# A graph layer moved to the transposed layout, with unrolled loops in the layer before it

**Trace summary.** One profiled execution on the slowest core, in us unless ns is written; L12 is line 12 of the kernel. 1 busy time (PEld: TensorE's weight loads), 2 busy tenths in 40 slices (PEclk: granted clock), 3 DMA queues, 4 the chain that ended last, 5 costly groups with the idle time before them and its releaser, 6 DMA issues. The chain is left out here.

```text
span 3048.3 us, 51750 instructions
## 1 busy us (share of the span) xinstructions
PE 2818.0 (92%) x16632; PEld 2582.5 (85%) x16632; DVE 2233.3 (73%) x4486; ACT 1638.7 (54%) x3111; POOL 1719.2 (56%) x1235
## 2 busy tenths in 40 slices
PE   4999988999999996999999989999999899999997
PEld 3777777888888885799999978999999789899996
DVE  7898866766677763677777755777777557878887
ACT  4767746666666662244444444555556345555554
POOL 4555524333333330088888842777778317777776
PEclk9999999999999998999999999999999899999999
DMA  4544450222222222333333322333334313333333
GB/s 154 165 155 151 162 167 32 88 88 85 66 82 88 88 88 90 93 102 112 124 123 111 104 73 61 96 108 117 100 100 128 102 58 94 106 98 114 110 97 102
DMA packets 169667, 318.62 MB, mean 105 GB/s; under 512 B 13984, under 2 KB 115744, under 8 KB 162848
## 3 DMA queue, kind: packets, MB, share of 16 engines
q1 hardware_dynamic: 169504, 316.53, 32.6%
HBM read 278.99 MB, written 37.49 MB: 104 GB/s over the span
## 5 line engine op out<-in xcount | busy, mean ns | idle before, releaser
L1991 POOL TENSOR_TENSOR wts_lo<-ring,wts_hi 128x768 fp32r<-128x768 f32 (+1 forms) x351 | 631.5, 1800 | 310.8 <-ACT wts_hi L1302 310.6
L1999 POOL TENSOR_TENSOR ring<-ring,top_m 128x768 f32<-128x768 f32 (+1 forms) x321 | 595.5, 1856 | 271.0 <-ACT top_m L1291 271.0
L961 PE MATMUL ps<-wts_hi,values 128*128 128x384 f32 (+1 forms) x1404 | 486.6, 347 | 34.3 <-POOL wts_lo L1991 31.4
L926 PE MATMUL ps<-q_hi,keys 128*128 128x384 f32 (+1 forms) x1404 | 475.7, 339 | 41.8 <-ACT ring L1271 15.7
L963 PE MATMUL ps<-wts_lo,values 128*128 128x384 f32 (+1 forms) x1404 | 466.5, 332 | 0.0
L965 PE MATMUL ps<-wts_hi,values 128*128 128x384 f32 (+1 forms) x1404 | 466.3, 332 | 0.0
L927 PE MATMUL ps<-q_lo,keys 128*128 128x384 f32 (+1 forms) x1404 | 462.6, 329 | 0.0
L928 PE MATMUL ps<-q_hi,keys 128*128 128x384 f32 (+1 forms) x1404 | 462.4, 329 | 0.0
L1302 ACT ACTIVATE wts_hi<-ring 128x768 fp32r<-128x768 f32 (+1 forms) x351 | 287.2, 818 | 325.2 <-PE ps L965 315.5
L1967 POOL TENSOR_TENSOR row<-row,s_right 128x512 f32<-128x512 f32 (+1 forms) x182 | 221.1, 1221 | 322.3 <-ACT row L1158 321.1
L1743 DVE TENSOR_TENSOR ps<-ps,ring 128x384 f32<-128x384 f32 (+1 forms) x648 | 354.9, 548 | 56.3 <-ACT ring L1271 22.7
(11 more groups left out here) (178 smaller groups left out, 6231.0 us busy)
## 6 DMA issues: line engine op xcount, KB each, us to landing
adj_ring<-in_adj_t SPq DMA_DIRECT2D x312, 384.0 KB, 3.0
row_in<-in_adj SPq DMA_DIRECT2D x52, 1024.0 KB, 5.6
row_in<-in_adj SPq DMA_DIRECT2D x52, 640.0 KB, 6.4
adj_ring<-in_adj_t_end SPq DMA_DIRECT2D x39, 256.0 KB, 3.1
ring<-ht_mid SPq DMA_DIRECT2D x24, 384.0 KB, 6.2
ht_g<-ht_mid SPq DMA_DIRECT2D x24, 384.0 KB, 4.2
x_mid<-new_x SPq DMA_DIRECT2D x52, 128.0 KB, 2.0
ht_mid<-new_ht SPq DMA_DIRECT2D x52, 128.0 KB, 1.8
```

The lines of the kernel that those rows point to most:

```text
L926: pe.matmul(bank, keys[:, i, 0, of_j], q_hi[:, i, 0:GW[g]], start=(i == 0), stop=False)
L961: pe.matmul(bank, values[:, jb, 0, of_d], hi[:, u, 0:wide], start=(jb == 0), stop=False, skip_group_check=True)
L1991: nc.gpsimd.tensor_tensor(wts_lo[:, t % 2, :, 0:wide], slot_of(t), wts_hi[:, t % 2, :, 0:wide].bitcast(F32), ALU.subtract)\
L1999: nc.gpsimd.tensor_tensor(slot_of(t), slot_of(t), top_m[:, None, 0:GW[g]].broadcast_to((P, 2, GW[g])), ALU.subtract).then_inc(s["subbed"], 1)
```

**Starting point.**

- time, median of 3 runs: 3049.47 us (3046.65 to 3050.2)
- profiled execution: 3050.05 us, span 3048.3 us
- busy, whole span: PE 2818.0 us (92%), DVE 2233.3 (73%), ACT 1638.7 (54%), POOL 1719.2 (56%)
- mean granted TensorE clock: 0.988 of full speed
- layer 1, stretch of its blocks: about 520 to 1215 us of the span
- TensorE's wait for staged features at the start of layer 2: 16.9 us (ps L892 on the transfer ring<-ht_mid)
- ScalarE's table loads: 1 in the span, 1283 ns

**Computes.**

```python
def gnn1(x, adj_a, adj_b, ...):                 # layer 1; adj_a and adj_b are the same matrix here
    type_sum_a = adj_a @ x
    type_sum_b = adj_b @ x
    attn_a = sigmoid(concatenate([type_sum_a, x], axis=1) @ Wa.T + ba)
    attn_b = sigmoid(concatenate([type_sum_b, x], axis=1) @ Wb.T + bb)
    h = x @ W_sa
    s_left = h @ a_sa[0, :Hd]
    s_right = h @ a_sa[0, Hd:]
    scores = s_left[:, None] + s_right[None, :]
    e = where(adj_a != 0, exp(-leaky_relu(scores, 0.01)), 0.0)
    attn = e / (sum(e, axis=1, keepdims=True) + 1e-05)
    x_a = attn @ h
    x_b = adj_b @ (x @ W_gcnb) + b_gcnb
    return sigmoid(attn_a * x_a + attn_b * x_b)
h = maximum(layernorm(x), 0); x = x + gnn0(h, adj)   # ((adj + normalised mask) @ h) / its row sums
h = maximum(layernorm(x), 0); x = x + gnn1(h, adj, adj, ...)
h = maximum(layernorm(x), 0); x = x + gnn2(h, adj, adj, ...)   # softmax attention, adj added to the scores
h = maximum(layernorm(x), 0); x = x + gnn3(h, adj, ...)        # two attention layers weighted by adj
```

**Modification.** Layer 1 takes the layout of layers 2 to 4: groups of three destination blocks, pairs of source blocks, and the adjacency matrix that is already turned. TensorE no longer turns adjacency or attention. ScalarE rounds the adjacency pair (adj_hi), makes the leaky value with Prelu, once for each source block with that block's column as bias, and the exponential, which goes to PSUM. VectorE masks the exponential twice, into the rounded attention (att_hi) and the whole one (att), and adds up the whole one for the row sums. GpSimd makes both remainders (adj_lo, att_lo). The work after the sums (mix, gates, tanh, normalisation) is spread over the steps of the next group, and that of the last group over the preparation of layer 2, whose inputs have buffers of their own. Layer 0's loop is written out in full.

```diff
 def blocks(engine, slot):
-    pairs = NB // 2
-    for k in range(2):
-        slot(0, k)
-    with engine.Fori(1, pairs - 1) as half:
-        for k in range(2):
-            slot(half, k)
-    for k in range(2):
-        slot(pairs - 1, k)
...
+            for p in range(PAIRS):
+                g, step = divmod(p, STEPS)
+                t = p + 3
+                if ADJ_RING_1 <= t < PAIRS:
+                    sp.wait_ge(first["att"], t - ADJ_RING_1 + 1)
+                    sp.wait_ge(first["adj_lo"], t - ADJ_RING_1 + 1)
+                    load_adj_1(t)
+                if step == 0 and g >= 2:
+                    store_1(g - 2)
+                if step == 2 and g >= 1:
+                    load_base_1(g - 1)
+                if p == 0:
+                    sp.wait_ge(first["prep_mm"], NB)
+                    load_weights(2)
+                if step == 3 and g == GROUPS - 1:
+                    sp.wait_ge(first["stored"], 32 * (GROUPS - 2))
+                    for staging in range(GROUPS - 2):
+                        stage_ht(2, staging)
+            store_1(GROUPS - 2)
+            load_base_1(GROUPS - 1)
+            sp.wait_ge(first["logit"], 2 * PAIRS)
+            stage_ht(2, GROUPS - 2)
+            sp.wait_ge(first["mix_mm"], NB)
+            sp.wait_ge(first["mix_read"], NB)
+            at_col = query_at(2)
+            sp.dma_start(weights[:, :, at_col:at_col + D], w_q.rearrange(rows_of, p=P)).then_inc(layers[2]["wq_in"], 16)
...
+            def prep_1(g):
+                for i, b0 in enumerate(PIECES[:4]):
+                    if b0 == blocks_to(g):
+                        pe.wait_ge(first["ht_piece"][i], 16)
+                wait_past(pe, first["left_out"], g)
                 for i in range(DC):
-                    pe.matmul(prep_b_ps[k][:, 0:D + 1], ht_in[k][:, i, :], sa_cols[:, i, :], start=(i == 0),
+                    mm = pe.matmul(split(left_ps[:, 0:GW[g]], g), left_cols[:, i, :], ht_1[:, blocks_of(g), i, :],
+                                   start=(i == 0), stop=(i == DC - 1))
+                mm.then_inc(first["left_mm"], 1)
+                for b in range(blocks_to(g), blocks_to(g) + GB[g]):
+                    wait_past(pe, first["prep_lo"], b - 3)
+                    for i in range(DC):
+                        mm = pe.matmul(ps[:, b % 4, 0:D + 3], ht_1[:, b, i, :], sa_cols[:, i, :], start=(i == 0),
+                                       stop=(i == DC - 1))
...
+            def multiply_1(banks, vals, hi, lo, p, done):
+                g, step = divmod(p, STEPS)
+                wide = GW[g]
+                for u in range(2):
+                    jb = 2 * step + u
+                    for o in range(DC):
+                        bank = banks[:, o, 0:wide]
+                        of_d = slice(o * P, (o + 1) * P)
+                        pe.matmul(bank, vals[:, jb, 0, of_d], hi[:, p % 2, u, 0:wide], start=(jb == 0), stop=False,
+                                  skip_group_check=True)
+                        pe.matmul(bank, vals[:, jb, 0, of_d], lo[:, p % 2, u, 0:wide], start=False, stop=False,
+                                  skip_group_check=True)
+                        mm = pe.matmul(bank, vals[:, jb, 1, of_d], hi[:, p % 2, u, 0:wide], start=False,
+                                       stop=(jb == NB - 1), skip_group_check=True)
+                mm.then_inc(done, 1)
...
+            def mix(g, k):
...
+                pe.wait_ge(first["type_out"], g + 1)
+                for i in range(DC):
+                    pe.matmul(bank[:, 0:D + 2], type_t[:, i, of_k], mix_cols[:, i, :], start=(i == 0),
                               stop=(i == DC - 1))
+                pe.wait_ge(first["sum_out"], g + 1)
+                pe.matmul(bank[:, D + 2:D + 4], att_sum[:, of_k], ones[:, 0:2], start=True, stop=True)\
...
-            def turn_step(half, k, g):
-                if g < NCH:
-                    turn(s, row_in[k], stream(half, k, g, GSTEPS, 3), g,
-                         lambda: wait_adj(pe, s, half, k, g))
-                else:
-                    turn(s, row[k], stream(half, k, g, GSTEPS, 3), g - NCH,
-                         lambda: pe.wait_ge(s["ready"], NCH * (2 * half + k) + g - NCH + 1))
-            def layer1(half, k):
-                b = 2 * half + k
-                wait_past(pe, s["sums_read"], b - 1 + s["block0"])
-                for g in range(GSTEPS):
-                    if after := chunk_after(half, k, g, GSTEPS, AHEAD):
-                        turn_step(*after)
-                    if g < NCH:
-                        multiply(s, sum_ps[k], values, stream(half, k, g, GSTEPS, 3), g)
-                    else:
-                        multiply(s, score_ps[k], values2, stream(half, k, g, GSTEPS, 3), g - NCH)
-                    if not (isinstance(half, int) and b == 0):
-                        if g == 3:
-                            turn_ts(*previous(half, k))
...
+            for p in range(PAIRS):
+                g, step = divmod(p, STEPS)
+                if step == 0:
+                    wait_past(pe, first["type_out"], g)
+                pe.wait_ge(first["adj_lo"], p + 1)
+                multiply_1(type_ps, values, adj_hi, adj_lo, p, first["type_mm"])
+                if step == 0:
+                    wait_past(pe, first["att_out"], g)
+                pe.wait_ge(first["att_lo"], p + 1)
+                multiply_1(att_ps, values2, att_hi, att_lo, p, first["att_mm"])
+                if g >= 1:
+                    if step < GB[g - 1]:
+                        mix(g - 1, step)
+                    if 0 <= step - 4 < GB[g - 1]:
+                        turn_att(g - 1, step - 4)
+                    if 0 <= step - 9 < GB[g - 1]:
+                        turn_h_1(g - 1, step - 9)
...
                     prep(n, g)
+                    if n == 2 and g in ONE_TAIL_PE:
+                        for k in range(GB[last]):
+                            ONE_TAIL_PE[g](last, k)
...
-            def positive_part(half, k, c):
-                b = 2 * half + k
-                if c == 0:
-                    act.wait_ge(s["left_here"], b + 1)
-                wait_past(act, s["turned"], GSTEPS * (b - 2) + NCH + c + 1)
-                act.activation(row[k][:, cols(c, width(c))], s_right[:, cols(c, width(c))], ACT.Relu,
-                               bias=st(k, 26), scale=99.0).then_inc(s["raw_done"], 1)
-            def exponential(half, k, c):
-                b = 2 * half + k
-                act.wait_ge(s["arg_done"], NCH * b + c + 1)
-                act.activation(row[k][:, cols(c, width(c))], row[k][:, cols(c, width(c))], ACT.Exp,
-                               bias=st(k, 27), scale=-0.01).then_inc(s["exp_done"], 1)
...
+            def leaky_logit(t):
+                g, step = divmod(t, STEPS)
+                wait_past(act, first["exp_done"], t - 1)
+                for u in range(2):
+                    jb = 2 * step + u
+                    act.activation(logit[:, t % 2, u, 0:GW[g]], left_row[:, cols_of(g)], ACT.Prelu,
+                                   bias=right_col[:, jb:jb + 1], alpha=0.01).then_inc(first["logit"], 1)
+            def exponential_1(t):
+                wide = GW[t // STEPS]
+                act.wait_ge(first["logit"], 2 * t + 2)
+                wait_past(act, first["att"], t)
+                act.activation(exp_ps[:, :, 0:wide], logit[:, t % 2, :, 0:wide], ACT.Exp, scale=-1.0)\
+                   .then_inc(first["exp_done"], 1)
+            def adj_hi_part(t):
+                wide = GW[t // STEPS]
+                act.wait_ge(first["adj_in"][t % ADJ_RING_1], 16 * (t // ADJ_RING_1 + 1))
+                wait_past(act, first["type_mm"], t - 1)
+                act.activation(adj_hi[:, t % 2, :, 0:wide], adj_1[:, t % ADJ_RING_1, :, 0:wide], ACT.Copy)\
+                   .then_inc(first["adj_hi"], 1)
...
+            for p in range(-3, PAIRS):
+                g, step = divmod(p, STEPS)
+                if p > 0 and step == 0:
+                    att_copy(g - 1)
+                    sum_copy_1(g - 1)
+                if 0 <= p + 1 < PAIRS:
+                    adj_hi_part(p + 1)
+                if p + 3 < PAIRS:
+                    leaky_logit(p + 3)
+                if 0 <= p + 2 < PAIRS:
+                    exponential_1(p + 2)
+                if p >= 0 and step == STEPS - 1:
+                    type_copy(g)
+                if g >= 1:
+                    if step == 4:
+                        gate_exp(g - 1)
+                    if 0 <= step - 5 < GB[g - 1]:
+                        tanh(g - 1, step - 5)
+                    if 0 <= step - 8 < GB[g - 1]:
+                        normalised_1(g - 1, step - 8)
+                    if 0 <= step - 10 < GB[g - 1]:
+                        turned_h_copy_1(g - 1, step - 10)
+            att_copy(GROUPS - 1)
...
-            def masked(half, k, c):
-                b = 2 * half + k
-                w = width(c)
-                wait_adj(dve, s, half, k, c)
```

(211 more changed lines are left out.)

551 lines of the change are left out of this document (239 added, 312 removed).

**Forecast.** The prediction took TensorE to bound layer 1. Layer 1's 145 us less, most of a 16.9 us wait before layer 2 and a few microseconds either way from unrolling made about 165 less: 2885 us, range 2835 to 2955.

**Outcome.** Change in run time: -4.2%.

The changed kernel takes 2919.27 us (median of 4 runs, 2917.09 to 2926.13) against 3049.84 us before: ratio 0.9578, 95% interval [0.9561, 0.9595], 131 us less. The profiled execution has a span of 2917.0 us.

What follows compares the result with a forecast made beforehand.

Steps and rivals of the forecast that it cites:

- What bounds the layer: Old layer 1: TensorE was taken as the bound, busy 196.21 of 200 us; a block took 26.7 us.
- The layer's sum: Layer 1: 26 blocks at 693 us were to fall to 548 us, 145 less.
- floor of 512 us: New layer 1 on TensorE: wide pairs 434 us, narrow ones some 38, mix and turns after the sums 40.
- the stalls: New layer 1: waits with one buffer of exponentials and the chain, about 4.5 us in each of 8 groups, 36 us.
- a chain from attention over remainder and GpSimd's small step: New layer 1: attention, remainder, 0.97 us normalisation step, shift; given as a reason for about 4.5 us of stalls per group.
- the 0.97 that was carried over: GpSimd's small normalisation step in the new layer 1, taken at 0.97 us from the profile of the kernel before.
- Hand-over and layer 0: Start of layer 2: most of a 16.9 us wait should go; unrolling layer 0: a few microseconds either way.
- The other side: Layer 1, ScalarE: two table loads per pair if Prelu and Exp can't share one, ending about 3070 us; slower had chance 0.05.

**Why the prediction was right about the gain, and wrong about its parts.**

The main cause of the measured 131 us is that TensorE no longer turns adjacency and attention in layer 1: the changed kernel with 1352 turns put back on TensorE took 3008.2 us, 89 us more than without them. The other 42 us are seen in the traces: layer 1 with the turns put back takes 680.0 us against 706.8 in the old layout, the hand-over to layer 2 gains 23, the part ahead of layer 1 gains 7, and the later layers lose 15. The new layout is part of the cause too. The old kernel with 988 of its 1352 turns left out gained only 52 us, because a second limit stood behind them: with the making of the attention cut down as well, on ScalarE, GpSimd and VectorE alike, it gained 90 us (2959.6 us). Which of these engines set that limit, and what lies behind it, was not separated.

- **What bounds the layer.** The prediction took TensorE as the bound of the old layer 1, from 196 busy of 200 us. That was true as far as it went: TensorE was busy for 690 of 707 us. It did not say how near the next limit was. With most turns gone a block took 25.0 us instead of 26.7, and TensorE was busy for 366 of 400 us.
- **The layer's sum.** The prediction forecast that layer 1 falls from 693 to 548 us, 145 less. The trace shows 706.8 and 590.2, 116.5 less. Its floor of 512 us for products, mix and turns was good: with VectorE's shift and new features (a block's output of the layer) done behind the next attention instead of ahead of it, layer 1 took 523.8 us from first to last product (459.31 to 983.12), with TensorE busy for 358.8 of 360 us.
- **The step that failed: the stalls.** They were put at 4.5 us for each of 8 groups, 36 us. That change of order alone took the kernel from 2919.3 to 2854.1 us and so gave back 65 us, 8 us for each group. The prediction named a chain from attention over remainder and GpSimd's small step (the power of one column that the normalisation needs) to VectorE's shift. The trace has this chain, but it runs on: the new features stand behind the shift and ahead of the next attention, and the prediction did not name them. Three pairs of each group are 6.8 to 7.2 us apart. In them VectorE waits 24.6 us / 18 = 1.4 us for GpSimd's step, though that step takes only 0.56 us instead of the 0.97 that was carried over, and the new features take 1.84 us on average instead of 0.42. Both together, in three pairs, are 8.4 us for each group. TensorE's granted clock is also lower there, 0.92 of full speed (2.4 GHz) as a mean of 21 us with waits, against 1.00 in the 18 us before, when it had no gaps.
- **Why the new features are slow.** In all 18 of them between 600 and 1000 us the operation ends 0.27 to 0.29 us after GpSimd's remainder of the adjacency, which runs beside it (694.94 + 1.93 against 694.74 + 1.85). Where no GpSimd operation was under way as it began, with the new features moved behind the attention, it took 0.42 us. An operation of the same size with an input in PSUM took 0.48 us in all 18 cases, 12 of them beside the same GpSimd work. The Trainium skill's page "SBUF — State Buffer", section "SBUF: two separate sides", says that VectorE and GpSimd share a pair of ports, held by one of them for a whole instruction, when the VectorE operation has two SBUF inputs (against a GpSimd operation that reads SBUF) or runs in a fast mode. The trace agrees here, with 1.93 against 0.42 us. For VectorE's scaling of 256 columns, which has one SBUF tensor as input, one rule does not fit both cases: it took 1.09 to 1.46 us beside GpSimd's subtraction of two inputs, but 0.35 us beside its add of one half (one input, 2.15 us). The lines show one case of each:

```profile
677.36 2.15 POOL L2053 TENSOR_SCALAR x<-x 128x768 f32<-128x768 f32 x1
...
678.24 0.35 DVE L1708 TENSOR_SCALAR mixed<-mixed,gate 128x256 f32<-128x256 f32 x1
...
681.27 1.85 POOL L2046 TENSOR_TENSOR att_lo<-att,att_hi 128x768 fp32r<-128x768 f32 x1
...
681.82 1.44 DVE L1708 TENSOR_SCALAR mixed<-mixed,gate 128x256 f32<-128x256 f32 x1
```

- **Hand-over and layer 0.** Up to 16.9 us were expected from the earlier staging of layer 2's inputs and "a few microseconds" from unrolling. From layer 1's last product to layer 2's first score the time fell from 80.1 to 56.9 us, 23.3 less; the last group's work now stands between the products of the preparation, TensorE's idle time there fell from 27 to 6 us, and the granted clock is 1.00 instead of 0.83; no run took these apart. Layer 0 with the preparation gained 6.7 us; the old kernel with its loops written out, and nothing else changed, gained 4.
- **What was not expected at all.** Layers 2 to 4 take 15.2 us longer (1810.5 against 1795.3) on the same instructions. Their products are in flight for 339 ns instead of 335, and so they are in every run of the new layer (338 to 339) and the old one (335), with the old loops kept or written out. Bringing the tiles back to multiples of 64 bytes left the time at 2919.4 us, so neither that offset nor the loops are the cause; it is open.
- **The other side.** The way in which the change could have lost was two ScalarE table loads for each pair. The changed kernel loads one table in the whole span, 1283 ns, as before; Prelu costs 603 ns for 384 columns and no load. The Trainium skill's page "ScalarE: Activation LUTs", section "What ACT_TABLE_LOAD costs", gives about 1283 ns for the load, and the trace agrees.

The total, 34 us above the predicted 2885, stayed inside 2835 to 2955 because the errors have both signs, which is luck. Against the forecast, layer 1 gained 28.5 us too little and the later layers lost 15.2; the hand-over gained about 6 more and layer 0 about 7 where none was counted; the last 3 us are the rounding of the forecast's sum.

**What to carry to other kernels.**

When one engine is full, ask what a stretch takes without the work that is to go, since the next limit may stand within a few per cent: take the work out of the old kernel and look at the busy share of the engine that was full. In a pipeline over pairs, write every step that waits for another engine's answer behind the operation that the next pair hangs on; here the order of two statements on VectorE was worth 65 us, half as much as the whole change. Price a small VectorE operation by its inputs and by what GpSimd runs beside it, not by its columns alone.

**What the runs showed of the hardware.**

A VectorE operation with two SBUF inputs took 1.67 to 1.93 us beside a GpSimd subtraction of two 128x768 inputs, and 0.42 us where GpSimd was idle as it began. GpSimd gave way too: with the new features moved behind the attention, GpSimd's remainder of the attention took up to 2.05 us when such a VectorE operation was under way as it began, against 1.84 on average with the old order. Even a VectorE operation on 6 columns with a constant (L1694) took 0.89 us beside that subtraction, ending 0.02 to 0.03 us after it. Twelve turns of 128x128 fp32 in a row held TensorE for 1.23 us, 0.10 us each. In end-to-end time the changed kernel lost 89 us / 1352 = 0.066 us for each turn put back, and the old one gave back 52 us / 988 = 0.053 us for each turn left out.
